# Score products of a gated cross-attention block on 64 rows of the array each, even heads below and odd heads above

## The chip, the cores and the metric

The kernel runs on one core of a Trainium2 chip. The metric is the device time of one execution in microseconds (us); the runs shown lie between 1044.51 and 1046.32, with a median of 1044.95.

## What is computed

For 32 batch rows, each with 256 positions of width 256 and a context of 77 positions of width 192, the reference does this:

```
q = (layernorm(x) @ Wq + bq)   16 heads of width 16
k, v = (ctx @ Wk + bk), (ctx @ Wv + bv)
scores = q . k / 4 ;  attn = softmax(scores) ;  out = attn @ v
x  = x + tanh(g_xattn) * (relu(out @ W1 + b1) @ W2 + b2)
x2 = layernorm(x)
p  = softmax(max(x2 @ gate_W + gate_b, 1e-4)), the two largest of 8 experts
x  = x + tanh(g_ffn) * sum over the two of weight * (x2 @ expert_W + expert_b) / 2
```

All is float32. The kernel reaches that accuracy by splitting each operand into a high and a low part and summing three products (`split_product`, line 703).

## The kernel before

One step of the outer loop works on four batch rows at different stages: the projections and the row maxima of row b (`front`), the attention and the MLP of row m = b-1 (`mid`), the gate and experts 0 to 4 of row e = b-2 (`first`), and experts 5 to 7 of row f = b-3 (`last`). There are 35 steps for 32 rows. On each engine the order within a step is written out by hand in its own `step` function; the engines meet only through semaphores. Nothing plans or reorders.

The part that the change touches is the attention of row m.

- **Stacks.** The keys and the queries of a head are laid out as 64 values (`SLOT`): high and low parts, the row maximum, zeros. Two heads fill 128 partitions. TensorE transposes the stacks; `kz_copy` moves the keys out of PSUM bank `t1`: ScalarE the lower 64 partitions (line 591), VectorE the upper 64 (line 1202). In `kz` each pair of heads has two blocks of 77 columns: one with the even head in the lower rows and zeros in the upper ones, and one the other way round. The zeros come from a memset at the start (line 438). `qsT` holds the queries of both heads of a pair.
- **Scores.** `scores(b, g)` (line 748) works out the two heads 2g and 2g+1 of group g, one matmul of 128 rows and 256 columns each, into one PSUM bank: even groups into `t0`, odd groups into `t1`. It waits until the exponentials of group g-2, which used the same bank, are done.
- **Exponentials.** `exps(b, g)` on ScalarE (line 537) reads the bank twice: once into `p_f` in float32, once into `p_hi` in float16. Both go into a ring of four groups.
- **Low parts.** `p_low` forms `p_lo` = `p_f` - `p_hi`: VectorE for groups 0, 2 and 7 (line 1134), GpSimd for 1, 3, 4, 5 and 6 (line 367).
- **Values.** `attend(b, u, g)` (line 762) multiplies the probabilities of group g with the values, 12 matmuls of 17 columns.

TensorE's order (line 939 on): transposes of x, scores 0 and 1, expert 5, transposes of the context, gate scores, scores 2, attend 0, scores 3, keys and values, attend 1, scores 4, `queries`, attend 2, scores 5 and 6, expert 6, attend 3, scores 7, `high_transposes`, attend 4, expert 7, attend 5, 6 and 7, and then, up to the end of the step: products for the row maxima, experts 0 to 4, the two MLP layers, the query stacks, and the transposes of the second norm.

ScalarE's order (line 626): exponentials 0 and 1, the copy of the context transposes, exponential 2, the gate's exponential `gexp`, exponentials 3 and 4, `k_high`, exponentials 5, 6 and 7, then `highT_copies` (`khT`, `qhT`).

GpSimd's order (line 446): `p_low` 1, 3, 4, 5, 6, then `key_blocks` (`k_block`, which needs `khT`), the stacking of the gate's weights, `key_blocks` again.

VectorE's order around it (line 1311): `p_low` 0, gate operations 1 to 4, `p_low` 2, gate operations 5 to 7, `kv_with_bias`, 8 and 9, `q_with_bias` (writes `q`), 10 (`gw`), `q_high` (`q_hi`), 11, the additions of expert 5 with 12 and 13 (`comb`) between them, the additions of expert 6, `reciprocals` and `normalise` of the first half, `p_low` 7.

Of the kernel before, what the change touches and what calls it, by code (L numbers as in the profile page):

```python
# [18 lines left out]
F16 = mybir.dt.float16  # L19
I32 = mybir.dt.int32  # L20
ALU = mybir.AluOpType
ACT = mybir.ActivationFunctionType
AX = mybir.AxisListType

P = 128
B, N, D = 32, 256, 256
M, DT = 77, 192
# [10 lines left out]
SLOT = 64  # L38
SHIFT = 3 * DH
PAIRS = H // 2  # L40
# [4 lines left out]

MAX_CHUNKS = [[(0, 6)], [(6, 2), (8, 4)], [(12, 4)]]
EARLY = 7 + 5
CONSTS = EARLY + 1 + 7
PARTS = 4
POOL_LOW = (1, 3, 4, 5, 6)  # L50
VECTOR_LOW = (0, 2, 7)
# [10 lines left out]
def gated_block(nc, x, y, g_xattn, g_ffn, Wq, bq, Wk, bk, Wv, bv, W1, b1, W2, b2,  # L62
# [5 lines left out]
    with ExitStack() as ctx:  # L68
        def sb(name, shape, dt=F32):
            return ctx.enter_context(nc.sbuf_tensor(name, shape, dt))  # L70
# [58 lines left out]
        khT = sb("khT", [P, KC, M], F16)  # L129
        k_block = sb("k_block", [P, H, M], F16)  # L130
        row_max = sb("row_max", [P, T, H])
        kz = sb("kz", [P, PAIRS, 2, M], F16)
        qsT = sb("qsT", [P, PAIRS, N], F16)
        RING = 4
        p_f = sb("p_f", [M, RING, 2 * N])
# [30 lines left out]
        TT = [bank("t0"), bank("t1")]  # L166
# [8 lines left out]
        consts_ready, waits_met = sem("consts_ready"), sem("waits_met")  # L175
# [22 lines left out]
        kz_in_psum, kz_done = sem("kz_in_psum"), sem("kz_done")  # L198
# [27 lines left out]
        def at_least(eng, semaphore, value):  # L226

            if value > 0:
                eng.wait_ge(semaphore, value)
# [92 lines left out]
        def _(pool):  # L322
# [112 lines left out]
            pool.memset(k_stack[:, :, SHIFT:SHIFT + 2], -1.0).then_inc(consts_ready, 1)  # L435
            pool.memset(k_stack[:, :, SHIFT + 2:SLOT], 0.0).then_inc(consts_ready, 1)
            pool.memset(q_stack[:, :, :, SHIFT + 2:SLOT], 0.0).then_inc(consts_ready, 1)
            pool.memset(kz[:], 0.0).then_inc(consts_ready, 1)

            pool.memset(v_hi[:, :, :, DH:DV], 1.0).then_inc(consts_ready, 1)  # L440
            pool.memset(v_lo[:, :, :, DH:DV], 0.0).then_inc(consts_ready, 1)
# [40 lines left out]
        def _(act):  # L482
# [108 lines left out]
            def kz_copy(b):  # L591

                act.wait_ge(kz_in_psum, b + 1)
                at_least(act, scores_ready, 8 * b)
                src = T_KEYS[:].bitcast(F16)[:, 0:PAIRS * MP].rearrange("p (j m) -> p j m", j=PAIRS)[:, :, 0:M]
                act.activation(kz[0:SLOT, :, 0, :], src[0:SLOT], ACT.Copy).then_inc(kz_done, 1)

            def qs_copy_a(b):
                act.wait_ge(qs_in_psum, 2 * b + 1)
# [88 lines left out]
        def _(pe):  # L688
# [59 lines left out]
            def scores(b, g):  # L748

                if g == 0:  # L750
                    pe.wait_ge(kz_done, 2 * b + 2)
                    pe.wait_ge(qsa_done, b + 1)
                    pe.wait_ge(qsb_done, b + 1)
                if g < 2:
                    at_least(pe, x1_done, 2 * b - 1 + g)
                at_least(pe, exps_done, 2 * (8 * b + g - 1))
                for e in range(2):
                    mm = pe.matmul(TT[g % 2][0:M, e * N:(e + 1) * N], kz[:, g, e, :], qsT[:, g, :],  # L758
                                   start=True, stop=True)
                mm.then_inc(scores_ready, 1)  # L760

            def attend(b, u, g):

                if g == 0:
                    pe.wait_ge(v_split, 2 * b + 2)
                    pe.wait_ge(max_taken, 6 * b + 6)
                if g in VECTOR_LOW:
                    pe.wait_ge(p_lo_vector, len(VECTOR_LOW) * b + VECTOR_LOW.index(g) + 1)
                else:
                    pe.wait_ge(p_lo_pool, len(POOL_LOW) * b + POOL_LOW.index(g) + 1)  # L770
                r, half = g % RING, g // 4
                for e in range(2):
                    h = 2 * g + e
                    for t in range(T):
                        at = (t * (H // 2) + h % (H // 2)) * DV
                        hi, lo = p_hi[:, r, e, t * P:(t + 1) * P], p_lo[:, r, e, t * P:(t + 1) * P]
                        dst = S[half][:, at:at + DV]
                        pe.matmul(dst, lo, v_hi[:, u, h, :], start=True, stop=False)  # L778
                        pe.matmul(dst, hi, v_lo[:, u, h, :], start=False, stop=False)  # L779
                        mm = pe.matmul(dst, hi, v_hi[:, u, h, :], start=False, stop=True)  # L780
                mm.then_inc(av_done, 1)
# [157 lines left out]
            def step(pair, u, s):  # L939

                _, _, b = row(pair, u, 0)
                _, mu, m = row(pair, u, -1)
                _, eu, e = row(pair, u, -2)
                _, fu, f = row(pair, u, -3)
                front, mid, first, last = has(s, 0), has(s, -1), has(s, -2), has(s, -3)
                if front:
                    transposes_x(b, u)
                if s == 1:
                    largest_weight_transposed()
                if mid:  # L950
                    scores(m, 0)
                    scores(m, 1)
                if s == B + 1:
                    gate_scores(e, eu)
                if last and s <= B + 1:
                    experts(f, fu, 5, s - 3)
                if front:
                    transposes_y(pair, b, u)
                if first and s <= B:
                    gate_scores(e, eu)  # L960
                if mid:
                    scores(m, 2)
                    attend(m, mu, 0)
                    scores(m, 3)
                if s == 0:
                    first_weights()
                if front:
                    keys_values(b)
                if s == 1:
                    power_spread()  # L970
                if mid:
                    attend(m, mu, 1)
                    scores(m, 4)
                if front:
                    queries(b)
                if mid:
                    attend(m, mu, 2)
                    scores(m, 5)
                    scores(m, 6)
                if last:  # L980
                    experts(f, fu, 6, s - 3)
                if mid:
                    attend(m, mu, 3)
                    scores(m, 7)
                if front:
                    high_transposes(b)
                if mid:
                    attend(m, mu, 4)
                if last:
                    experts(f, fu, 7, s - 3)  # L990
                if mid:
                    attend(m, mu, 5)
                    attend(m, mu, 6)
                    attend(m, mu, 7)
                if front:
                    scores_for_max(b, 0)
                if first:
                    experts(e, eu, 0, s - 2)
                if s == B + 1:
                    experts(e, eu, 1, s - 2)  # L1000
                    experts(e, eu, 2, s - 2)
                    experts(e, eu, 3, s - 2)
                    combT_transposes(e, eu)
                    experts(e, eu, 4, s - 2)
                    expert_biases(e)
                    experts(e, eu, 5, s - 2)
                if mid:
                    output_transposes(m)
                if first and s <= B:
                    combT_transposes(e, eu)  # L1010
                if front:
                    scores_for_max(b, 1)
                if first and s <= B:
                    experts(e, eu, 1, s - 2)
                    expert_biases(e)
                if front:
                    scores_for_max(b, 2)
                if s == 0:
                    other_weights()
                if front:  # L1020
                    key_stack_transposes(b)
                if mid:
                    mlp_up(m, 0)
                if front:
                    scores_for_max(b, 3)
                if mid:
                    mlp_up(m, 1)
                if front:
                    scores_for_max(b, 4)
                if first and s <= B:  # L1030
                    experts(e, eu, 2, s - 2)
                if front:
                    scores_for_max(b, 5)
                if mid:
                    mlp_down(m)
                if first and s <= B:
                    experts(e, eu, 3, s - 2)
                if front:
                    query_stack_transposes(b, 0)
                    query_stack_transposes(b, 1)  # L1040
                if first and s <= B:
                    experts(e, eu, 4, s - 2)
                if mid:
                    second_norm_transposes(m)
                if s == 1:
                    experts_weights()
# [5 lines left out]
        def _(dve):  # L1052
# [149 lines left out]
            def kz_copy(b):  # L1202

                dve.wait_ge(kz_in_psum, b + 1)
                at_least(dve, scores_ready, 8 * b)
                src = T_KEYS[:].bitcast(F16)[:, 0:PAIRS * MP].rearrange("p (j m) -> p j m", j=PAIRS)[:, :, 0:M]
                dve.tensor_copy(kz[SLOT:2 * SLOT, :, 1, :], src[SLOT:2 * SLOT]).then_inc(kz_done, 1)

            def stack_max(b):

# [258 lines left out]
```

## Time and profile before

| | us |
|---|---|
| median of the runs shown | 1044.95 |
| the profiled execution | 1045.09 |
| its span, first to last instruction | 1043.4 |
| TensorE busy | 952.3 |
| VectorE busy | 859.8 |
| ScalarE busy | 718.2 |
| GpSimd busy | 624.8 |

The profiled execution lies 1.7 us above its span, which is what surrounds the first and last instruction, and 0.14 us above the median. A matmul's duration runs from its start to its modelled end and is longer than the distance to the next one, so the busy time of TensorE overlaps itself and is counted once. A row of the profile that ends in brackets tells how long its engine was idle before it and what ended that. One step in the steady part of the loop takes 30.51 us.

### The profile page before, as it was taken

The numbers are of one execution on the slowest core, as the hardware profiler recorded it, in microseconds if no ns is written. First come the engines' busy times: TensorE is split into PE (matmuls) and PEld (weight loads), VectorE is DVE, ScalarE is ACT, GpSimd is POOL, SyncE is SP. The second block draws the span as 40 slices with busy tenths as digits, with TensorE's granted clock in tenths as the row PEclk, the third lists the DMA queues.
The fourth block names the chain that finished last, engine by engine and source line by source line (L and its number), as shares of the span: only waits on it lengthen the run. The fifth ranks groups of instructions, "written<-read, shape, count | busy, mean of one in ns | idle before, by whom it ended". The sixth has DMA issues, their size and how long they took to land.

```text
span 1043.4 us, 26063 instructions
## 1 busy us (share of the span) xinstructions
PE 952.3 (91%) x9410; PEld 691.7 (66%) x9410; DVE 859.8 (82%) x2134; ACT 718.2 (69%) x1517; POOL 624.8 (60%) x792
## 2 busy tenths in 40 slices
PE   2669999999999999999999999999999999999997
PEld 2456667667666766766676776667677667767763
DVE  4676888888888888888888888888888888888875
ACT  4556677767767776776777677777767777776661
POOL 4525655566765556675556667555666755566643
PEclk9667999999999999999999999999999999999999
DMA  6000000000000000000000000000000000000000
GB/s 200 14 11 4 14 24 24 24 22 14 24 15 24 24 24 21 15 25 14 24 24 24 21 14 24 14 24 24 24 21 15 24 14 25 24 12 12 11 12 21
DMA packets 17471, 24.61 MB, mean 24 GB/s; under 512 B 2798, under 2 KB 8896, under 8 KB 17344
## 3 DMA queue, kind: packets, MB, share of 16 engines
q1 hardware_dynamic: 17344, 22.94, 6.9%
q8 instruction: 77, 1.26, 0.5%
q14 instruction: 50, 0.41, 0.1%
HBM read 14.54 MB, written 8.39 MB: 22 GB/s over the span
## 4 chain that ended last, share of the span: by engine, by line
PE 64%; DVE 19%; issue 12%; POOL 3%; ACT 1%; DMA 1%; SPq 0%; POOLq 0%; DVEq 0%; ACTq 0%
PE g L709 19%; PE e L709 16%; PE t L892 9%; DVE p_lo L1137 4%; PE t L758 4%; PE s L843 3%; DVE acc L1154 3%; POOL rstd L359 2%; PE g L919 2%; PE s L778 2%; DVE comb L1307 2%; DVE x L1238 1%; DVE xn L1254 1%; DVE o L1188 1%; PE g L718 1%
## 5 line engine op out<-in xcount | busy, mean ns | idle before, releaser
L371 POOL TENSOR_TENSOR p_lo<-p_f,p_hi 77x512 f16<-77x512 f32 x160 | 182.9, 1158 | 223.6 <-ACT p_hi L543 223.6
L709 PE MATMUL e<-we_hi,x2T_lo 128*128 128x512 f16 x496 | 189.7, 382 | 0.0
L709 PE MATMUL e<-we_hi,x2T_hi 128*128 128x512 f16 x496 | 188.9, 381 | 0.0
L709 PE MATMUL e<-we_lo,x2T_hi 128*128 128x512 f16 x496 | 188.9, 381 | 0.0
L542 ACT ACTIVATE p_f<-t 77x512 f32<-77x512 f32 x256 | 152.2, 594 | 27.0 <-PE t L758 26.5
L543 ACT ACTIVATE p_hi<-t 77x512 f16<-77x512 f32 x256 | 152.2, 595 | 0.0
L1154 DVE SCALAR_TENSOR_TENSOR acc<-e,comb,acc 128x256 f32<-128x256 f32 x307 | 145.5, 474 | 3.0 <-PE e L709 0.7
L778 PE MATMUL s<-v_hi,p_lo 77*128 77x17 f16 x1024 | 101.1, 173 | 30.5 <-DVE p_lo L1137 24.8
L778 PEld LDWEIGHTS s<-v_hi,p_lo 77*128 77x128 f16 x1024 | 83.9, 96 | 60.4 <-DVE p_lo L1137 27.7
L1199 DVE TENSOR_REDUCE row_max<-s 128x6 f32<-128x462 f32 (+1 forms) x192 | 107.8, 576 | 10.4 <-PE s L843 10.3
L780 PE MATMUL s<-v_hi,p_hi 77*128 77x17 f16 x1024 | 99.2, 170 | 0.0
L779 PE MATMUL s<-v_lo,p_hi 77*128 77x17 f16 x1024 | 99.1, 171 | 0.0
L619 ACT ACTIVATE scaled<-e,comb 128x256 f32<-128x256 f32 x126 | 52.9, 471 | 66.3 <-PE e L709 66.3
L1137 DVE TENSOR_TENSOR p_lo<-p_f,p_hi 77x512 f16<-77x512 f32 x96 | 88.0, 916 | 8.8 <-ACT p_hi L543 8.8
L758 PE MATMUL t<-qsT,kz 128*77 128x256 f16 x512 | 91.8, 282 | 2.9 <-ACT p_hi L543 2.5
L357 POOL TENSOR_TENSOR ve<-mv,ln_eps 128x2 f32<-128x2 f32 x32 | 6.2, 194 | 137.5 <-DVE mv L1249 137.5
L779 PEld LDWEIGHTS s<-v_lo,p_hi 77*128 77x128 f16 x1024 | 83.2, 97 | 7.3 <-issue 0.3
L709 PEld LDWEIGHTS e<-we_hi,x2T_hi 128*128 128x128 f16 x496 | 48.6, 98 | 59.3 <-issue 1.1
L425 POOL TENSOR_TENSOR k_block<-own_head,khT 128x616 f16<-128x616 f16 x64 | 81.7, 1278 | 5.2 <-ACT khT L573 5.2
L709 PE MATMUL g<-oT_hi,w_lo 128*128 128x256 f32 x256 | 80.7, 315 | 1.7 <-DVE oT_lo L1225 1.7
L780 PEld LDWEIGHTS s<-v_hi,p_hi 77*128 77x128 f16 x1024 | 82.2, 96 | 0.0
L588 ACT ACTIVATE h_hi<-g,b_cols 128x256 fp32r<-128x256 f32 x128 | 60.9, 475 | 29.1 <-PE g L709 27.3
(189 smaller groups left out, 2994.7 us busy)
## 6 DMA issues: line engine op xcount, KB each, us to landing
x_sb<-in_x SPq DMA_DIRECT2D x32, 256.0 KB, 2.6
out<-acc SPq DMA_DIRECT2D x32, 256.0 KB, 2.0
we_f<-in_L_ffn_expert_W SPq DMA_DIRECT2D x2, 1024.0 KB, 8.3
y_sb<-in_ctx SPq DMA_DIRECT2D x32, 57.8 KB
w_f<-in_L_xattn_W SPq DMA_DIRECT2D x2, 512.0 KB
wq_f<-in_L_xattn_Wq SPq DMA_DIRECT2D x1, 256.0 KB
wkv_f<-in_L_xattn_Wk SPq DMA_DIRECT2D x1, 192.0 KB
wkv_f<-in_L_xattn_Wv SPq DMA_DIRECT2D x1, 192.0 KB
```

The lines of the kernel that those rows point to most:

```text
L371: pool.tensor_tensor(p_lo[:, r].rearrange("m h n -> m (h n)"), p_f[:, r, :], p_hi[:, r].rearrange("m h n -> m (h n)"), ALU.subtract).then_ ...
L542: act.activation(p_f[:, r, :], TT[g % 2][0:M, :], ACT.Exp, scale=SCALE).then_inc(exps_done, 1)
L543: act.activation(p_hi[:, r].rearrange("m h n -> m (h n)"), TT[g % 2][0:M, :], ACT.Exp, scale=SCALE).then_inc(exps_done, 1)
L709: mm = pe.matmul(out_ap, a, c, start=(i == 0), stop=(i == n - 1))
L758: mm = pe.matmul(TT[g % 2][0:M, e * N:(e + 1) * N], kz[:, g, e, :], qsT[:, g, :], start=True, stop=True)
L778: pe.matmul(dst, lo, v_hi[:, u, h, :], start=True, stop=False)
L779: pe.matmul(dst, hi, v_lo[:, u, h, :], start=False, stop=False)
L780: mm = pe.matmul(dst, hi, v_hi[:, u, h, :], start=False, stop=True)
L892: mm = pe.matmul(T_DOWN[t][:, 0:D], a[:, c, rows], w[:, c, :], start=(c == 0 and i == 0), stop=(c == HC - 1 and i == 2))
L1137: dve.tensor_tensor(p_lo[:, r].rearrange("m h n -> m (h n)"), p_f[:, r, :], p_hi[:, r].rearrange("m h n -> m (h n)"), ALU.subtract).then_i ...
L1154: dve.scalar_tensor_tensor(out=acc[:, u, t, :], in0=BANK[product_banks(r)[i]][:, j * D:(j + 1) * D], scalar=comb[:, u, t, 2 * c + j:2 * c ...
L1199: dve.tensor_reduce(row_max[:, t, h:h + n], S[i % 2][:, 0:n * M].rearrange("p (h m) -> p h m", h=n), AX.X, ALU.max).then_inc(max_taken, 1)
```

## The change

The stationary operand of a score product has 64 rows rather than 128, without zero blocks. A call of `scores` works out two groups g and g+1 in four matmuls. Those of the lower rows (even heads) write bank `t0`, those of the upper rows (odd heads) bank `t1`. So group g now has the heads 2g and 2g+2, and group g+1 the heads 2g+1 and 2g+3 (g even), and `attend` counts its heads accordingly. The call waits for the exponentials of both groups before. It is made four times a row, for g = 0, 2, 4, 6, and attend 0 and attend 3 change their place.

```diff
-        kz = sb("kz", [P, PAIRS, 2, M], F16)
+        kz = sb("kz", [P, PAIRS, M], F16)
...
-            pool.memset(kz[:], 0.0).then_inc(consts_ready, 1)
...
-                act.activation(kz[0:SLOT, :, 0, :], src[0:SLOT], ACT.Copy).then_inc(kz_done, 1)
+                act.activation(kz[0:SLOT], src[0:SLOT], ACT.Copy).then_inc(kz_done, 1)
...
-                if g < 2:
-                    at_least(pe, x1_done, 2 * b - 1 + g)
-                at_least(pe, exps_done, 2 * (8 * b + g - 1))
+                if g == 0:
+                    at_least(pe, x1_done, 2 * b)
+                at_least(pe, exps_done, 2 * (8 * b + g))
                 for e in range(2):
-                    mm = pe.matmul(TT[g % 2][0:M, e * N:(e + 1) * N], kz[:, g, e, :], qsT[:, g, :],
-                                   start=True, stop=True)
-                mm.then_inc(scores_ready, 1)
+                    for side in range(2):
+                        slot = slice(side * SLOT, (side + 1) * SLOT)
+                        mm = pe.matmul(TT[side][0:M, e * N:(e + 1) * N], kz[slot, g + e, :], qsT[slot, g + e, :],
+                                       start=True, stop=True)
+                        if e == 1:
+                            mm.then_inc(scores_ready, 1)
...
-                    h = 2 * g + e
+                    h = 4 * (g // 2) + g % 2 + 2 * e
...
                 if mid:
                     scores(m, 0)
-                    scores(m, 1)
...
                 if mid:
+                    attend(m, mu, 0)
                     scores(m, 2)
-                    attend(m, mu, 0)
-                    scores(m, 3)
...
                 if mid:
                     attend(m, mu, 2)
-                    scores(m, 5)
+                    attend(m, mu, 3)
                     scores(m, 6)
                 if last:
                     experts(f, fu, 6, s - 3)
-                if mid:
-                    attend(m, mu, 3)
-                    scores(m, 7)
...
-                dve.tensor_copy(kz[SLOT:2 * SLOT, :, 1, :], src[SLOT:2 * SLOT]).then_inc(kz_done, 1)
+                dve.tensor_copy(kz[SLOT:2 * SLOT], src[SLOT:2 * SLOT]).then_inc(kz_done, 1)
```

`scores(m, 4)`, ahead of `queries`, keeps its place. The count of constants to wait for (`CONSTS`) falls by one.

## Rows read from the trace of the kernel before

**Rows 1.** Busy time of TensorE, from the page's first part.

```profile
PE 952.3 (91%) x9410; PEld 691.7 (66%) x9410; DVE 859.8 (82%) x2134; ACT 718.2 (69%) x1517; POOL 624.8 (60%) x792
```

**Rows 2.** The chain that ended last, shares of the span by engine.

```profile
PE 64%; DVE 19%; issue 12%; POOL 3%; ACT 1%; DMA 1%; SPq 0%; POOLq 0%; DVEq 0%; ACTq 0%
```

**Rows 3.** Windows: length, busy PE, PEld, DVE, ACT, POOL; granted clock; DMA share; GB/s.

```profile
506.97:520.22 13.25, 12.39 (x163) 8.97 (x161) 11.77 (x30) 11.86 (x25) 7.55 (x7) 1.00 0.09 26
520.22:532.90 12.68, 12.68 (x103) 9.86 (x104) 11.14 (x29) 7.56 (x19) 9.64 (x15) 1.00 0.06 23
532.90:537.48 4.58, 3.96 (x33) 2.37 (x31) 3.36 (x8) 2.66 (x4) 2.12 (x3) 1.00 0.00 0
...
75.00:85.00 10.00, 9.60 (x71) 7.15 (x70) 5.75 (x15) 6.83 (x15) 3.06 (x3) 0.50 0.10 32
```

**Rows 4.** Timeline of TensorE in the same row: start, duration, line, operation.

```profile
510.39 0.39 PE L758 MATMUL t<-qsT,kz 128*77 128x256 f16 x2
...
512.55 0.39 PE L758 MATMUL t<-qsT,kz 128*77 128x256 f16 x2
...
514.54 0.61 PE L758 MATMUL t<-qsT,kz 128*77 128x256 f16 x4
514.98 0.38 PE L709 MATMUL e<-we_hi,x2T_lo 128*128 128x512 f16 x1
...
520.22 0.18 PE L778 MATMUL s<-v_hi,p_lo 77*128 77x17 f16 x1 [0.75 <-DVE p_lo L1137]
```

**Rows 5.** Timeline of ScalarE in the same row.

```profile
510.23 0.62 ACT L542 ACTIVATE p_f<-t 77x512 f32<-77x512 f32 x1
...
511.90 0.22 ACT L624 ACTIVATE gexp<-gshift 128x16 f32<-128x16 f32 x1 [0.57 <-DVE gshift L1284]
...
512.50 0.58 ACT L543 ACTIVATE p_hi<-t 77x512 f16<-77x512 f32 x1
512.98 0.59 ACT L542 ACTIVATE p_f<-t 77x512 f32<-77x512 f32 x1
513.48 0.58 ACT L543 ACTIVATE p_hi<-t 77x512 f16<-77x512 f32 x1
513.95 0.41 ACT L550 ACTIVATE k_hi<-kv 77x256 f16<-77x256 f32 x1
514.97 0.59 ACT L542 ACTIVATE p_f<-t 77x512 f32<-77x512 f32 x1 [0.60 <-PE t L758]
...
517.99 0.29 ACT L573 ACTIVATE khT<-g 128x154 f16<-128x154 f16 x1
```

**Rows 6.** Timeline of VectorE in the same row.

```profile
511.78 0.68 DVE L1137 TENSOR_TENSOR p_lo<-p_f,p_hi 77x512 f16<-77x512 f32 x1
...
514.42 0.69 DVE L1167 TENSOR_TENSOR q<-g,bq_rows 128x512 f32<-128x512 f32 x1
515.02 0.46 DVE L1300 SCALAR_TENSOR_TENSOR gw<-gcount,gfloor 128x16 f32<-128x16 f32 x1
515.40 0.41 DVE L1174 CAST q_hi<-q 128x512 f16<-128x512 f32 x1
...
516.73 0.58 DVE L1307 SCALAR_TENSOR_TENSOR comb<-gw,ffn_scale,grt 128x16 f32<-128x16 f32 x1
517.23 0.99 DVE L1154 SCALAR_TENSOR_TENSOR acc<-e,comb,acc 128x256 f32<-128x256 f32 x2
...
518.83 1.33 DVE L1137 TENSOR_TENSOR p_lo<-p_f,p_hi 77x512 f16<-77x512 f32 x1
```

**Rows 7.** Timeline of GpSimd in the same row.

```profile
513.16 2.29 POOL L371 TENSOR_TENSOR p_lo<-p_f,p_hi 77x512 f16<-77x512 f32 x2 [1.74 <-ACT p_hi L543]
516.12 2.27 POOL L371 TENSOR_TENSOR p_lo<-p_f,p_hi 77x512 f16<-77x512 f32 x2 [0.67 <-ACT p_hi L543]
518.36 1.25 POOL L425 TENSOR_TENSOR k_block<-own_head,khT 128x616 f16<-128x616 f16 x1
```

**Rows 8.** Timeline of GpSimd at the start.

```profile
7.19 1.12 POOL L438 MEMSET kz<- 128x1232 f16 x1
...
12.50 1.27 POOL L364 TENSOR_TENSOR xb<-x_sb,b2g_rows 128x512 f32<-128x512 f32 x1 [3.88 <-DVE ffn_scale L1071]
```

More of the change, by code:

```diff
@@ L47 @@
 EARLY = 7 + 5
-CONSTS = EARLY + 1 + 7
+CONSTS = EARLY + 1 + 6
 PARTS = 4
```

## Prediction

> **What bounds the kernel now.** I read the busy shares first. TensorE is busy for 91% of the span [rows 1], and the chain that ended last is 64% TensorE but also 19% VectorE [rows 2]. A faster score product therefore pays only where TensorE itself sets the end. So I cut one steady row (one step of the loop, 506.97 to 537.48) into three stretches [rows 3]. The middle one, 520.22 to 532.90, has TensorE busy for all of its 12.68 us; it holds no score product. The last one, 4.58 us, waits for the second norm on VectorE and GpSimd; it holds none either. All sixteen score products stand in the first, 13.25 us long, and there TensorE is busy for only 12.39.
>
> What ends that first stretch is `attend(m, 7)` at 520.22, after 0.75 us of idle time that VectorE's `p_lo` of group 7 ended [rows 4]. That subtraction started at 518.83 and took 1.33 us, to 520.16 [rows 6]; the same operation for group 2 is half as long [rows 6]. Here it stood against GpSimd's first `k_block`, 518.36 to 519.61 [rows 7]: the end of `p_lo` lies 0.55 us behind the end of `k_block`. `gw` shows the same: 515.02 to 515.48, a 16-element operation that ended as GpSimd's pair of `p_lo` ended (513.16 + 2.29 = 515.45), and `comb` too (516.73 to 517.31, inside the GpSimd pair 516.12 to 518.39). So some VectorE operations wait for the GpSimd instruction in progress and get in when it ends. The page "SBUF — State Buffer" of the Trainium skill (section "SBUF: two separate sides") says that a VectorE operation with two SBUF inputs and a GpSimd one hold a shared port pair exclusively, each for its whole instruction; these rows agree.
>
> `k_block` starts when ScalarE has copied `khT` (517.99), which is queued behind the exponentials of group 7 [rows 5]. So the true chain of the first stretch is: exponentials in order, `khT`, `k_block`, `p_lo` 7, `attend` 7. VectorE's own queue arrives at `p_lo` 7 only 0.5 us after `k_block` has begun.
>
> **The change, part by part.**
>
> (a) The score products. Before, four of them cost 514.54 to 514.98, that is 0.11 us each [rows 4]; there are as many after it, of half the rows. No row shows two products that use separate rows, so the cost of a call of four is bounded by 0.22 us (they go two at a time) and 0.44 (one after another as now). I take 0.22, because each side writes its own bank and nothing in the code orders the two. The saving, 16 x 0.11 / 2 = 0.88 us a row, falls into a stretch in which TensorE ends by waiting; its price there is nothing. It would be 29 x 0.88 = 25.5 us if TensorE were the bound there. The page "TensorE: Matmul & The Clock Gate" of the Trainium skill ("Part 3: Packing small matmuls") says that matmuls in different row groups run at once; no row here shows it.
>
> (b) The waits, now per pair of groups. This is what costs. I follow one row. The two exponentials of a group occupy ScalarE for 0.97 us (512.98 to 513.95), and the second ends 1.08 us after the first starts (513.48 + 0.58) [rows 5].
>
> - Groups 2 and 3: group 2 used to be issued ahead of `attend(m, 0)`, group 3 at 510.39. Now both go at 510.39. From first product to exponential takes 0.43 us (514.54 to 514.97 [rows 4, 5]), so exponential 2 starts at 510.82 rather than 510.23. That is hidden: `gexp` behind it waits until 511.90 for VectorE anyway, so exponential 3 still ends at 512.50 + 0.58 = 513.08.
> - Groups 4 and 5: group 4 needed exponential 2 only and went at 512.55. Now the call needs exponential 3 as well. TensorE follows the operation it waits for by 0.06 us (`p_lo` 7 ends at 520.16, `attend` starts at 520.22 [rows 4, 6]), so it goes at 513.14, 0.59 later. Behind it stand `queries`, hence VectorE's `q`: 514.42 becomes 515.01.
> - ScalarE: exponential 4 at 513.14 + 0.43 = 513.57, `k_hi` at 514.54 for some 0.28 (its 0.41 less 0.13 or so, by which neighbours overlap: an estimate), exponential 5 at 514.82, ended at 515.90.
> - Groups 6 and 7: both need exponential 5: 515.96. Exponential 6 starts at 516.39, 7 at 517.36, `khT` at 518.33. It was 517.99: 0.34 later, although exponential 5 started 0.15 earlier.
> - GpSimd: it follows an exponential by 0.08 us (513.08 to 513.16 [rows 5, 7]). `p_lo` 6 (exponential 6 ends at 517.47) runs until 518.71, half of a pair being some 1.15; `khT` is there as well, so `k_block` is 0.34 later too and ends at 519.95.
> - VectorE: `q` at 515.01, `gw` held by GpSimd's `p_lo` 4 (exponential 4 ends at 514.65) until 515.88, `q_hi` from 515.83, then the queue as now, `comb` at 517.16. The additions of expert product 6 need its last matmul: TensorE starts its six at 515.96 + 0.22 = 516.18; they are twice as wide as score products, so 0.22 apart and 0.38 long, and end at 516.18 + 5 x 0.22 + 0.38 = 517.66. From these additions to `p_lo` 7 is 518.83 - 517.23 = 1.60 us [rows 6], so it is ready at 517.66 + 0.04 + 1.60 = 519.30, still held until 519.95, and ends 0.55 later at 520.50.
> - TensorE reaches `attend` 7 at about 520.0 (today 519.47, plus the 0.5 us of waiting ahead of groups 6 and 7), so the wait for `p_lo` 7 stays the last: 520.56 against 520.22. Sum: +0.34 us a row.
>
> Steady rows are steps 3 to 31, 29 of them: 29 x 0.34 = +9.9 us.
>
> (c) Other rows. In steps 1 and 2 TensorE runs at half clock (granted 0.50 in 75 to 85 [rows 3]) and 96% busy, so exponential 3 is long done when groups 4 and 5 come and no wait is added, and groups 6 and 7 come together; I take 0.5 us of gain each (between 0 and 1.76, which is half of sixteen products at 0.22). In step 32, which has no row in front, group 7 moves ahead of expert product 6: 0.5 us (between 0 and 1). Together -1.5.
>
> (d) The removed memset of `kz`, 1.12 us on GpSimd at 7.19, sits ahead of an idle time of 3.88 us of the same engine [rows 8]: nothing, and at most 1.1 if that cover went. The copies into `kz` keep their sizes: nothing. Group 0 now waits for both halves of `x1`; the second norm needs them too, and its transposes are queued on TensorE ahead of the score products: nothing.
>
> (e) Change between 64-row and 128-row products: at most the time that a product is in flight beyond its spacing, about 0.17 us (0.28 less 0.11), eight times a row. Ahead of groups 4 and 6 TensorE is idle anyway; behind them it delays `q` and expert product 6 by 0.17, and `p_lo` 7 is ready at 519.47, below 519.95. I take nothing. The Trainium skill, "TensorEngine Tiling (Array Packing)", Key Properties, says that switching the tiling mode drains the engine; by that rule the sum stays, for the reason just given.
>
> Profiled execution: 1045.1 + 9.9 - 1.5 = 1053.5; I write 1053. It lies 0.1 above the median of the runs shown, which is no difference.
>
> **Rivals.**
>
> 1. The two halves don't overlap (the change doesn't do what it says). Each call takes 0.44, and the lower bank is complete one product later, so exponentials 4 and 6 each start 0.11 later: +0.56 a row, 16.2 less 0.5 for the slow-clock rows: 1061. For it: no row shows overlap. Against: separate rows and banks.
>
> 2. The port falls to GpSimd. `q_hi` would begin at 515.83 to 515.9, and GpSimd's `p_lo` 5 at 515.90 + 0.08 = 515.98. Today the two never meet. If GpSimd wins, `q_hi` waits until 517.1, `comb` is held by `p_lo` 6 and ends at 518.7, `p_lo` 7 is ready at 520.3 and ends near 521.0: +0.85, or 24.7 - 1.5: 1068. The margin is some 0.1 us; for VectorE speaks that it was already waiting behind `gw`, and in the rows a waiting VectorE operation got in between two GpSimd ones.
>
> 3. Faster: `p_lo` 7 gets ahead of `k_block`. It decides where `khT` ends later than VectorE arrives (519.30). Then `p_lo` 7 takes half of its 1.33 and ends at 519.97, 0.19 earlier than now: -5.5 - 1.5, 1038. Against it: by my times `k_block` starts 0.6 us before. For it: that order is only 0.6 us away.
>
> 4. No change: the added wait is met earlier than I count, or `k_hi` falls elsewhere, and only (c) is left: 1044.
>
> **How the numbers follow.** Forecast 0.45, rival 1 0.20, rival 2 0.14, rival 3 0.08, rival 4 0.13. The forecast's own range is 1048 to 1057 (0.15 to 0.45 a row). The range 1043 to 1066 takes in rivals 1 and 4 and leaves out rival 3 and most of 2. About 0.2%, 2 us, is what a measurement of this kernel can tell from no change: faster 0.10, within it 0.13, slower 0.77.
>
> **What would show it.** Score rows in fours, four calls a row; two of the four starting together (or 0.11 apart: rival 1). The call for groups 4 and 5 idle about 0.5 us until ScalarE's exponential 3; `q` 0.6 us later in the row; a wait of 0.4 to 0.5 ahead of groups 6 and 7; `k_block` 0.3 later; TensorE's idle time ahead of `attend` 7 still ended by `p_lo`; TensorE's busy share down; a row of 30.85 us where it was 30.51. Rival 2 shows as a `q_hi` of over 1 us, rival 3 as a last `p_lo` of half its length. The prediction is wrong if a row is below 30.5, or if the middle stretch is not 12.68.

## The result, and the profile after

The changed kernel takes 1057.66 us (median of 4 runs, 1056.29 to 1059.69) against 1044.85 for the kernel before on the same chip: a ratio of 1.0114 with a 95% interval of 1.0099 to 1.0129. It is slower, by 12.8 us. The profiled execution took 1059.69 and is the longest of the four; its span is 14.5 us longer than that of the kernel before (1057.9 against 1043.4).

The head of the page and its chain of waits, to be read beside [rows 1] and [rows 2]:

```profile
span 1057.9 us, 26031 instructions
PE 953.5 (90%) x9410; PEld 667.2 (63%) x9410; DVE 831.2 (79%) x2134; ACT 718.8 (68%) x1517; POOL 633.1 (60%) x791
PE 53%; ACT 15%; DVE 14%; issue 13%; POOL 3%; DMA 0%; SPq 0%; ACTq 0%; POOLq 0%; DVEq 0%
```

ScalarE holds 15% of the chain where it held 1%, and TensorE has lost 11 points: the exponentials have come onto the path. TensorE's busy time hasn't fallen (953.5 us, it was 952.3), though the score products have half the rows. The windows of one steady row show where (length, busy PE, PEld, DVE, ACT, POOL, granted clock, DMA share, GB/s); they answer to [rows 3]:

```profile
512.39:526.00 13.61, 12.36 (x162) 8.22 (x161) 10.93 (x30) 11.87 (x25) 7.84 (x7) 1.00 0.08 25
526.00:538.67 12.67, 12.67 (x103) 9.80 (x104) 11.16 (x30) 7.57 (x19) 9.65 (x15) 1.00 0.06 23
538.67:543.24 4.57, 3.95 (x33) 2.38 (x32) 3.35 (x8) 2.67 (x4) 2.12 (x3) 1.00 0.00 0
```

All of the 0.34 us that this row is longer stand in the first stretch, 13.61 us instead of 13.25. The other two are as they were. Over the 28 steady rows, counted from one copy of `x2T_hi` to the next, a row takes 30.85 us (30.83 to 30.88); it was 30.50 (30.48 to 30.53).

The same row, engine by engine (start, duration, line, operation; take 5.42 off a start to compare it with [rows 4 to 7]). First TensorE, the call for groups 4 and 5 in two answers of the timeline, then the call for groups 6 and 7, and `attend` 7:

```profile
518.54 0.30 PE L759 MATMUL t<-qsT,kz 64*77 64x256 f16 x2 [0.40 <-ACT p_hi L542]
...
518.68 0.27 PE L759 MATMUL t<-qsT,kz 64*77 64x256 f16 x2
518.89 0.39 PE L708 MATMUL g<-wq_hi,xnT_lo 128*128 128x256 f32 x1
...
521.39 0.41 PE L759 MATMUL t<-qsT,kz 64*77 64x256 f16 x4 [0.20 <-ACT p_hi L542]
521.74 0.39 PE L708 MATMUL e<-we_hi,x2T_lo 128*128 128x512 f16 x1
...
526.00 0.18 PE L780 MATMUL s<-v_hi,p_lo 77*128 77x17 f16 x1 [0.31 <-DVE p_lo L1134]
```

Two products end 0.30 us after the first starts, where one alone lasts 0.28: the two halves of the array do work at the same time. Four of them and the change back to 128 rows take 0.35 us (518.54 to 518.89), where four products took 0.44. Both calls wait for an exponential, 0.40 and 0.20 us.

ScalarE, and behind it VectorE and GpSimd:

```profile
518.99 0.59 ACT L541 ACTIVATE p_f<-t 77x512 f32<-77x512 f32 x1 [0.50 <-PE t L759]
...
521.84 0.59 ACT L541 ACTIVATE p_f<-t 77x512 f32<-77x512 f32 x1 [0.50 <-PE t L759]
...
523.76 0.30 ACT L572 ACTIVATE khT<-g 128x154 f16<-128x154 f16 x1
...
520.62 0.69 DVE L1164 TENSOR_TENSOR q<-g,bq_rows 128x512 f32<-128x512 f32 x1 [0.77 <-PE g L708]
521.23 0.17 DVE L1297 SCALAR_TENSOR_TENSOR gw<-gcount,gfloor 128x16 f32<-128x16 f32 x1
...
523.25 1.00 DVE L1151 SCALAR_TENSOR_TENSOR acc<-e,comb,acc 128x256 f32<-128x256 f32 x2 [0.34 <-PE e L708]
...
524.85 1.09 DVE L1134 TENSOR_TENSOR p_lo<-p_f,p_hi 77x512 f16<-77x512 f32 x1
...
524.14 1.26 POOL L425 TENSOR_TENSOR k_block<-own_head,khT 128x616 f16<-128x616 f16 x1
```

### The profile page after: what moved, and what is told of

The parts are those of the page before. It is cut to its first block, busy times and chain, and to the rows that moved or that the text cites. A ratio compares the mean times of both kernels' runs of the same rounds, so it can differ in the third digit from the quotient of the medians.

```text
span 1057.9 us, 26031 instructions
## 1 busy us (share of the span) xinstructions
PE 953.5 (90%) x9410; PEld 667.2 (63%) x9410; DVE 831.2 (79%) x2134; ACT 718.8 (68%) x1517; POOL 633.1 (60%) x791
## 3 DMA queue, kind: packets, MB, share of 16 engines
q8 instruction: 76, 1.25, 0.5%
## 4 chain that ended last, share of the span: by engine, by line
PE 53%; ACT 15%; DVE 14%; issue 13%; POOL 3%; DMA 0%; SPq 0%; ACTq 0%; POOLq 0%; DVEq 0%
PE e L708 17%; PE g L708 10%; PE t L894 9%; ACT p_f L541 6%; ACT p_hi L542 6%; DVE p_lo L1134 5%; PE t L759 4%; PE s L845 3%; POOL rstd L359 2%; PE g L921 2%; PE s L780 2%; DVE acc L1151 2%; DVE x L1235 1%; DVE xn L1251 1%; DVE o L1185 1%
## 5 line engine op out<-in xcount | busy, mean ns | idle before, releaser
L371 POOL TENSOR_TENSOR p_lo<-p_f,p_hi 77x512 f16<-77x512 f32 x160 | 191.3, 1196 | 227.4 <-ACT p_hi L542 223.9
L780 PE MATMUL s<-v_hi,p_lo 77*128 77x17 f16 x1024 | 97.5, 172 | 25.2 <-DVE p_lo L1134 21.5
L782 PE MATMUL s<-v_hi,p_hi 77*128 77x17 f16 x1024 | 95.8, 170 | 0.0
L781 PE MATMUL s<-v_lo,p_hi 77*128 77x17 f16 x1024 | 95.7, 170 | 0.0
L1134 DVE TENSOR_TENSOR p_lo<-p_f,p_hi 77x512 f16<-77x512 f32 x96 | 78.0, 812 | 14.3 <-ACT p_hi L542 12.7
L708 PEld LDWEIGHTS e<-we_hi,x2T_lo 128*128 128x128 f16 x496 | 48.3, 97 | 49.9 <-issue 12.8
```

Source lines behind the costliest of these rows:

```text
L371: pool.tensor_tensor(p_lo[:, r].rearrange("m h n -> m (h n)"), p_f[:, r, :], p_hi[:, r].rearrange("m h n -> m (h n)"), ALU.subtract).then_ ...
L708: mm = pe.matmul(out_ap, a, c, start=(i == 0), stop=(i == n - 1))
L1134: dve.tensor_tensor(p_lo[:, r].rearrange("m h n -> m (h n)"), p_f[:, r, :], p_hi[:, r].rearrange("m h n -> m (h n)"), ALU.subtract).then_i ...
```

## The experiments

A time is the median of a kernel's runs; a ratio is to the kernel before on the same chip; a row is the mean of 28 steady rows of the profiled execution.

| kernel | us | ratio, 95% interval | row |
|---|---|---|---|
| changed | 1057.66 | 1.0114 (1.0099 to 1.0129) | 30.85 |
| 128-row products, paired | 1065.93 | 1.0178 (1.0163 to 1.0193) | 31.12 |
| 64-row products, not paired | 1060.37 | 1.0124 (1.0109 to 1.0139) | 30.88 |
| changed, step 32 as before | 1057.46 | 1.0097 (1.0080 to 1.0114) | 30.87 |
| before, `p_lo` 7 first | 1030.43 | 0.9837 (0.9820 to 0.9854) | 29.94 |
| before, 8 spacers of 128 rows | 1047.98 | 1.0013 (1.0003 to 1.0023) | 30.57 |
| before, 8 spacers of 64 rows | 1094.35 | 1.0454 (1.0433 to 1.0475) | 32.11 |
| before, port freed | 1013.10 | 0.9683 (0.9667 to 0.9699) | 29.45 |
| changed, port freed | 1043.61 | 0.9976 (0.9966 to 0.9986) | 30.45 |
| 64 rows, not paired, port freed | 1027.10 | 0.9820 (0.9805 to 0.9835) | 29.81 |
| 128 rows, paired, port freed | 1050.08 | 1.0040 (1.0025 to 1.0054) | 30.70 |

**Two parts, one at a time.** The change does two things: it narrows the products and it issues them in pairs of groups. First the pairs alone (the zero blocks of `kz` and their memset are back as well):

```diff
-                        mm = pe.matmul(TT[side][0:M, e * N:(e + 1) * N], kz[slot, g + e, :], qsT[slot, g + e, :],
+                        mm = pe.matmul(TT[side][0:M, e * N:(e + 1) * N], kz[:, g + e, side, :], qsT[:, g + e, :],
```

> The changed kernel, its order and its waits per pair of groups, but each score product again on 128 rows with zero blocks (and the memset). Theory W (the paired waits cost the time, the 64-row form saves some of it on the way): the four products of a call take 0.44 us and the lower bank is complete 0.11 us later, twice in the chain, so a steady row is 31.05 us (30.85 changed, 30.51 before) and the time about 1064. Rival S (switching between 64-row and 128-row products costs the time): a row falls back to 30.5 to 30.6 and the time to 1045 to 1048.

Measured: a row of 31.12 us and 1065.93. Theory W holds, rival S falls: without any 64-row product the paired order costs 0.62 us a row, and the narrow form gives 0.27 back. Exponentials 4 and 6 start 0.56 us behind their call in this kernel and 0.45 in the changed one, where the lower bank is complete earlier; twice 0.11 is most of the 0.27. Its calls for groups 4 and 5 and for groups 6 and 7 wait like those of the changed kernel:

```profile
521.33 0.63 PE L759 MATMUL t<-qsT,kz 128*77 128x256 f16 x4 [0.45 <-ACT p_hi L543]
...
524.29 0.63 PE L759 MATMUL t<-qsT,kz 128*77 128x256 f16 x4 [0.29 <-ACT p_hi L543]
```

Then the narrow form alone, each group issued by itself where the kernel before had it:

```diff
+                at_least(pe, exps_done, 2 * (8 * b + g - 1))
+                side = g % 2
+                slot = slice(side * SLOT, (side + 1) * SLOT)
+                for e in range(2):
+                    mm = pe.matmul(TT[side][0:M, e * N:(e + 1) * N], kz[slot, g - side + e, :], qsT[slot, g - side + e, :],
```

> 64-row products with the changed kernel's heads and banks, but issued group by group (two products of one side) in the order and with the waits of the kernel before: the pairing alone is undone. Theory W: a steady row of 30.51 us within 0.1, the time 1045 within 2, the two products of a call 0.11 us apart. Rival S: seven changes of form into and out of 64 rows a row rather than four, so a row of 30.85 or more and a time of at least 1056.

Measured: a row of 30.88 us and 1060.37. Here theory W falls: with every wait as before, the row is 0.38 us longer all the same, as rival S had it. Each of the two costs is there, and in the changed kernel they don't add up. A reading that fits the rows, though no run tests it alone: the changed kernel goes to 64 rows four times a row and this one six times, and two of its four calls come out of a wait for an exponential, behind which the change of form can hide. The timeline of TensorE in this kernel:

```profile
519.23 0.41 PE L776 MATMUL t<-qsT,kz 64*77 64x256 f16 x2
519.57 0.39 PE L708 MATMUL g<-wq_hi,xnT_lo 128*128 128x256 f32 x1
```

Two products that need 0.22 us of distance hold the engine for 0.34.

**The price of a change of form.** I measured it by itself, in the kernel before, with small extra products whose output is never read, one ahead of each product for the row maxima:

```diff
                 for h, n in MAX_CHUNKS[c]:
+                    pe.matmul(S[i % 2][0:M, 504:512], ident16[0:64, 0:M], ident16[0:64, 0:8], start=True, stop=True)
```

> The kernel before with eight small extra products a row (77 x 8, 128 rows, on a constant; their output is never read), one ahead of each product for the row maxima, in the stretch where TensorE is the bound. It is the control for the next run: by the spacing of the kernel's own smallest products (0.025 to 0.03 us) a row grows from 30.50 by 0.2 to 0.4 us.

> The same with the eight extra products on 64 rows rather than 128, each between two 128-row products. Theory W2 (entering 64 rows costs about 0.07 us and leaving them about 0.13, as the timeline of the unpaired 64-row kernel suggests): a row is 8 x 0.2 = 1.6 us longer than with the 128-row ones. Rival N (the form itself costs nothing and the unpaired kernel's loss came from elsewhere): within 0.1 us of the 128-row ones.

The control's row grew by 0.07 us, less than the 0.2 to 0.4 expected; the 64-row spacers' by 1.61. The difference, 1.55 us over 8, is 0.19 us for entering the 64-row form and leaving it: theory W2. The timeline of the 64-row spacers, and then of the 128-row ones:

```profile
519.89 0.20 PE L843 MATMUL s<-ident 64*77 64x8 f16 x1
520.02 0.24 PE L844 MATMUL s<-k_block,qhT 128*128 128x154 f16 x1
520.19 0.20 PE L843 MATMUL s<-ident 64*77 64x8 f16 x1
520.32 0.30 PE L844 MATMUL s<-k_block,qhT 128*128 128x308 f16 x1
```

```profile
520.98 0.17 PE L843 MATMUL s<-ident 128*77 128x8 f16 x1
521.01 0.23 PE L844 MATMUL s<-k_block,qhT 128*128 128x154 f16 x1
521.07 0.17 PE L843 MATMUL s<-ident 128*77 128x8 f16 x1
521.10 0.29 PE L844 MATMUL s<-k_block,qhT 128*128 128x308 f16 x1
```

The next product starts 0.13 us behind a 64-row spacer and 0.03 behind a 128-row one. By the page "TensorEngine Tiling (Array Packing)" of the Trainium skill (Key Properties) a change of tiling mode drains the engine; the runs agree that it costs, 0.19 us a visit. Whether the engine is empty in between, the trace can't tell: the spacer is shown until 520.09 and the next product from 520.02, but the end of a product is modelled.

**The last attention row.** The steady rows explain 29 x 0.35 = 10.2 of the 12.8 us. In step 32 the changed kernel waits for exponentials too, and the granted clock is at half for longer. So in that step alone the groups go one by one as before:

> The changed kernel, but in step 32 alone (the attention of the last batch row, with no row in front) the score products go group by group in the order of the kernel before. Theory L (the part of the loss that the steady rows don't explain, some 3 us of 12.8, comes from the paired waits of step 32 and the half clock that follows them): steady rows stay at 30.85 us, the time is 1054 to 1055. Rival E (it comes from the first, half-clock rows or from where the clock happens to rise): 1057 to 1058, unchanged.

Measured: 1057.46, not the 1054 to 1055 of theory L; but the chip was slower with the kernel before as well (1047.1), so the ratios have to be compared: 1.0097 against 1.0114, intervals overlapping. By times alone this is inconclusive. The traces say more: from the `x2T_hi` of step 31 to that of step 32 it is 27.77 us in the kernel before, 29.82 in the changed one and 27.69 here. Windows of the changed kernel and then of this one:

```profile
1008.00:1012.00 4.00, 1.79 (x40) 1.13 (x38) 3.15 (x9) 2.95 (x7) 2.21 (x2) 1.00 0.00 0
1012.00:1016.00 4.00, 3.16 (x22) 1.32 (x23) 1.50 (x6) 3.27 (x7) 3.13 (x3) 0.55 0.03 6
1016.00:1020.00 4.00, 4.00 (x50) 2.11 (x49) 2.22 (x6) 0.02 (x1) 3.84 (x7) 0.60 0.01 2
```

```profile
1007.00:1011.00 4.00, 3.36 (x59) 2.19 (x58) 3.40 (x9) 3.79 (x9) 1.23 (x2) 1.00 0.00 0
1011.00:1015.00 4.00, 3.44 (x12) 1.16 (x13) 3.79 (x9) 2.75 (x6) 4.00 (x4) 0.62 0.02 6
1015.00:1019.00 4.00, 3.85 (x72) 2.59 (x71) 3.35 (x8) 1.08 (x2) 3.73 (x7) 0.95 0.01 2
```

In the changed kernel TensorE is busy for 1.79 of 4 us, then the clock is at its lower level for about 6.8 us (0.55 and 0.60 are mixtures of 1.2 and 2.4 GHz: 3.6 and 3.2 of the 4 us at the lower one); here for about 3.4. So 2.1 us belong to step 32, and to the pairs rather than to the narrow form: the step takes 29.81 to 29.89 us in all four kernels that pair there, the 128-row ones too, and 27.69 to 27.77 in the six that don't and whose port is not freed. (With the port freed, as told below, the unpaired kernels take 26.47 with 128 rows and 29.63 with 64.)

Behind step 32, both kernels end 1.5 us later than the one before (23.0 and 23.2 us after that copy, against 21.5), and the 128-row paired kernel doesn't (21.5). The granted clock goes with it. In the ten us from that copy it is 1.00 in the six of the twelve traces that end 21.5 us after it, and 0.83 in the six that end 23.0 to 23.2 after it, while TensorE is busy for 8.6 us in all twelve. A window of the kernel before, and one of the changed kernel:

```profile
1025.00:1029.00 4.00, 4.00 (x21) 1.78 (x19) 3.69 (x14) 0.00 (x0) 1.28 (x5) 1.00 0.00 0
```

```profile
1036.00:1040.00 4.00, 3.68 (x21) 1.60 (x22) 3.01 (x14) 0.22 (x1) 0.00 (x0) 0.57 0.00 0
```

What tips it is not shown: both sixes hold kernels with pairs and kernels without, and each kernel has only one trace. So these 1.5 us can't be put down to the change. Nor can the 0.8 us ahead of the steady rows: step 2 takes 35.24 us in the kernel before, 35.90 in the changed one and 35.14 in this one, which does the same there as the changed one.

**The port.** The chain of the prediction ends with `p_lo` 7 held by `k_block`. To test it, VectorE does `p_lo` 7 ahead of the first normalisation, in the kernel before:

```diff
+                if mid:
+                    p_low(m, 7)
                 if mid:
                     reciprocals(m, 0)
...
-                if mid:
-                    p_low(m, 7)
```

> The kernel before, with one move on VectorE: p_lo of group 7 goes ahead of the reciprocals and normalisation of the first eight heads, so it starts at about 518.14 of the row shown, before GpSimd's k_block (518.36) rather than after. Theory P (p_lo 7 is slow only because k_block is ahead of it at the shared port): it takes 0.69 us rather than 1.33, k_block starts 0.4 later, attend 7 goes 0.5 to 0.75 us earlier, a row is 29.9 to 30.05 us and the time 1028 to 1032. Rival Q (ScalarE's exponential 7 or TensorE itself would bound it at the same place): a row of 30.4 to 30.5 and 1042 to 1045.

Measured: a row of 29.94 us, 1030.43 us (1047.1 for the kernel before on the same chip). Theory P holds, and now it is GpSimd that waits, 1.69 us for the `k_block` that took 1.25 (VectorE's row, then GpSimd's):

```profile
511.24 0.80 DVE L1137 TENSOR_TENSOR p_lo<-p_f,p_hi 77x512 f16<-77x512 f32 x1
...
511.47 1.69 POOL L425 TENSOR_TENSOR k_block<-own_head,khT 128x616 f16<-128x616 f16 x1
```

The move also takes `p_lo` 7 ahead of 0.69 us of VectorE's own work (518.14 to 518.83 in the kernel before), so the time alone doesn't part the collision from the order. The lengths do: `p_lo` 7 takes 0.80 us instead of 1.33 and `k_block` grows. So a collision of two engines was part of the bound that hid the faster products. If it goes, do the 64-row products pay? I took away two more waits of TensorE that the trace of this run shows:

```diff
-                if front:
-                    scores_for_max(b, 0)
                 if first:
                     experts(e, eu, 0, s - 2)
+                if front:
+                    scores_for_max(b, 0)
...
                 if has(s, 1):
+                    if has(s, -1):
+                        pool.wait_ge(xn2_done, 2 * m + 2)
                     x_with_bias(n, nu)
```

> The kernel before with three moves against the port: p_lo 7 ahead of the first half's normalisation (as measured, a row of 29.94), expert product 0 ahead of the first product for the row maxima (TensorE waits 0.38 us for k_block there now), and GpSimd's addition xb behind VectorE's second norm, which it now holds for 1.27 us. Theory P: the two waits of TensorE, 0.38 and 0.62, go: a row of 28.95 to 29.2 us and a time of 1000 to 1010. Rival: the second norm is not the port but the chain of small operations ahead of it, and a row is 29.5 or more, 1018.

> The changed kernel with the same three moves. Theory T: with the port out of the way TensorE bounds nearly the whole row, and the paired form loses by its two waits for exponentials (0.4 and 0.5 us) more than the 0.88 us it saves less four changes of form: a row 0.3 to 0.7 us longer than the previous run's, more where p_lo 7 still comes behind k_block (its exponential ends at 518.45, k_block starts at 518.70). Rival U: where TensorE is the bound the 64-row form pays at last, and a row is shorter than the previous run's.

Measured: 29.45 us a row and 1013.10 for the kernel before, the fastest here; 30.45 and 1043.61 for the changed one. The first misses its range (28.95 to 29.2) by 0.3 us and stands near the rival's 29.5; of the two waits, that for the second norm is gone, but of the one for `k_block` 0.2 us is left, and a new one of 0.2 has come up for ScalarE's copy of `qsT`. Without these two the row would lie inside the range. The second is 1.0 us longer, more than expected, and rival U falls: with the port freed, the paired 64-row form loses more, not less. TensorE's idle time in the row is 0.5 us in the first kernel and 1.4 in the second, which waits for exponentials (0.6) and for `p_lo` 0 (0.3) besides. To part its two halves there, the same moves went on the other two kernels:

> 64-row products group by group in the order of the kernel before, with the three moves against the port. TensorE is busy nearly throughout there, so its own account should hold: five visits to the 64-row form a row (groups 0 and 1 together, 2, 3, 4, 5 and 6 together, 7: six, less none that adjoin) at the measured 0.19 us, 6 x 0.19 = 1.16, less 0.44 for the two visits in which the sides overlap: 0.72 over the unlocked kernel before (29.45), a row of 30.1 to 30.3 us. Rival: the visits are hidden as in the paired kernel and the row is 29.5 to 29.7.

> 128-row products in the paired order and with the paired waits, with the three moves against the port. Against the changed kernel with the same moves (30.45) it pays 0.88 us for products that don't overlap and saves four visits to the 64-row form, 4 x 0.19 = 0.78: a row of 30.5 to 30.8 us, the form a draw and the waits the loss. Rival: the waits hide the difference of the products and the row is 30.2 or less.

Measured: 29.81 and 30.70. The first lies between the theory (30.1 to 30.3) and the rival (29.5 to 29.7), so the price that I carried over was too high for this row: 0.36 us = six visits less the 0.44 that overlap saves, hence 0.13 us a visit on average (0.16 by TensorE's busy time, 29.43 against 28.92 us). Where a visit stands open, it costs more. The call for group 4, 128 rows and then 64 rows:

```profile
495.16 0.17 PE L782 MATMUL s<-v_hi,p_hi 77*128 77x17 f16 x1
495.19 0.39 PE L760 MATMUL t<-qsT,kz 128*77 128x256 f16 x2
```

```profile
502.99 0.17 PE L800 MATMUL s<-v_hi,p_hi 77*128 77x17 f16 x1
503.09 0.41 PE L778 MATMUL t<-qsT,kz 64*77 64x256 f16 x2
503.43 0.39 PE L710 MATMUL g<-wq_hi,xnT_lo 128*128 128x256 f32 x1
```

The 64-row product starts 0.10 us behind the last product of `attend` where the 128-row one starts 0.03 behind it, so entering costs 0.07. Leaving costs 0.12 (0.34 us for what takes 0.22). Together that is the 0.19 of the spacers. It is less on average because, for one, the call for group 2 is followed by `attend` 0, which in the kernel with 128 rows too starts 0.45 us behind its call and not 0.22. The second is as expected. With the port freed, TensorE is busy for 28.9 of 29.4 us in the unpaired 128-row kernel, and for 29.1 of 30.4 in the paired 64-row one; the windows of one row of each:

```profile
489.46:518.90 29.44, 28.92 (x294) 21.20 (x294) 25.00 (x67) 22.16 (x49) 19.50 (x25) 1.00 0.06 21
```

```profile
504.39:534.83 30.44, 29.07 (x294) 20.41 (x294) 24.49 (x67) 22.19 (x49) 19.74 (x25) 1.00 0.07 21
```

| row, us | not paired | paired |
|---|---|---|
| 128 rows | 30.50 | 31.12 |
| 64 rows | 30.88 | 30.85 |
| 128 rows, port freed | 29.45 | 30.70 |
| 64 rows, port freed | 29.81 | 30.45 |

With 128 rows, pairing costs 0.62 us a row, and 1.25 with the port freed; with 64 rows it costs nothing (-0.03) and 0.64. The narrow form costs 0.36 to 0.38 unpaired and gives 0.25 to 0.27 paired. In neither half of the table is a cell better than 128 rows unpaired.

## Why the prediction came out as it did

The time, 1057.66, lies inside the stated range of 1043 to 1066, but 0.66 us above the forecast's own range of 1048 to 1057, and nearer to rival 1 (1061) than to the forecast (1053). The time alone would not have told them apart; the rows do.

- **What bounds the row.** Right: no score product stood where TensorE set the end, the first stretch alone grew, and `p_lo` 7 behind `k_block` ended it. The run with `p_lo` 7 moved shows the collision.
- **(a) The products.** Right that they go two at a time, and that this gains nothing over the kernel before. The saving of 0.88 us a row was wrong, and with it the 25.5 us where TensorE is the bound: by the windows, TensorE is busy for 28.98 us of the row instead of 29.03, because every visit to the 64-row form takes back some 0.19 of the 0.22 that it saves. With the port freed, the narrow form loses 0.36 us a row unpaired and gains 0.25 paired. Against 128-row products in the same paired order it is worth 0.27.
- **(b) The waits.** The forecast was 0.34 us a row; measured 0.35. Less 5.42, the call for groups 4 and 5 stands at 513.12 (forecast 513.14), the call for 6 and 7 at 515.97 (515.96), `khT` at 518.34 (518.33), `p_lo` 7 at 519.43 and its end at 520.52 (519.30 and 520.50), `attend` 7 at 520.58 (520.56). `q` was 0.19 late (515.20 against 515.01): that is the change of form ahead of it, and it was covered as (e) said. Two details differ. `gw` and `comb` were no longer held (0.17 and 0.22 us); the GpSimd operation ahead of each was about to end when they came. And TensorE's waits ahead of the two calls were 0.40 and 0.20 us, not 0.5 and 0.4 to 0.5; it reached `attend` 7 at 520.27, not 520.0, so only 0.31 us of waiting was left there.
- **(e) The change of form.** The bound of 0.17 us a change holds (0.07 for entering, 0.12 to 0.13 for leaving), and what it costs is hidden here. It is not hidden in the unpaired kernel: there the narrow form makes the row 0.38 longer, which I had expected at 30.51 before that run.
- **(c) The other rows.** This is the term that failed: -1.5 us forecast, about +2.6 measured by the medians (12.8 less 10.2), and +4.3 between the two profiled executions (14.5 less 10.2). The 0.5 us of gain in step 32 was a loss of 2.1: I looked for the product that moves ahead, and not at the waits. With no row in front, there are no projections for TensorE to do between the calls, so the waits stand bare (1.18 and 0.84 us), and the clock falls behind them. The two half-clock rows gave nothing back that the traces show, and they are not half-clock rows: in step 2 of the kernel before (75.4 to 110.7) the granted clock is 0.75 on average and 1.00 from 105 on, so the window of ten us that I read doesn't stand for two steps. The rest, 0.8 us ahead of the steady rows and 1.5 us behind step 32, stays open, as said above.
- **Rival 2** was near: GpSimd's pair of `p_lo` 4 and 5 takes 2.64 us where a pair took 2.29. About 0.1 of that is exponential 5, which ends at 521.33 of the changed kernel's trace; for the rest `p_lo` 5 waited beside `q_hi` (521.35 to 521.78), and VectorE won.

The forecast was 1053; of the 4.7 us between it and 1057.66, 4.1 are term (c), 0.3 are the steady rows (10.2 against 9.9), and the rest is rounding and the base. The time lies inside the stated range because that was made wide enough for rival 1, not because (c) was understood: that much is luck.

## What to carry to other kernels

An engine that is busy for 91% may still not be what ends a row: look for the stretch that holds the operation to be made faster, and for what ends that stretch, before its saving is counted. When two groups are issued as one call, the call has the later wait of both; count what it holds up, above all in the last round, where less other work fills the gap. And where an operation of VectorE takes twice its usual time, look at what GpSimd does in the same microsecond: moving one subtraction gained 16.7 us on the same chip, and using the array's second half gained nothing in any kernel here over 128 rows unpaired.

## What the hardware showed that I had not expected

- A visit to the 64-row form costs 0.19 us (0.07 to enter, 0.12 to 0.13 to leave) where nothing hides it, around an 8-column product as around 256-column ones, so narrow products have to save more than that, each time the form changes. A call of four 256-column products saves 0.22.
- Products of 64 rows on the two halves overlap fully even where each has its own two products in a row: in the unpaired kernel, four products of groups 0 and 1 end 0.42 us after the first starts, as in a paired call (0.41) and as two products of one side do (0.41), against 0.60 with 128 rows.
- A wait for the port goes both ways: `k_block` grew from 1.25 to 1.69 us when `p_lo` 7 came first, and the row still shrank by 0.56.
- Six of the twelve traces have a stretch of half clock behind step 32 and end some 1.5 us later, with the same work; which kernels have it doesn't follow the change.
